# Read-back waited for at attention's first result, and the last experts' first batch prepared during attention

### What is the reference?

```python
# _L3_conv_ref: y is the 7x7 depthwise convolution, relu, batch norm
q = (y @ wq); k = relu(y @ wk); v = (y @ wv)          # per image, tokens h*w = 1024
attn = softmax(q @ k.T * attn_scale)
out = (attn @ v) @ wo

# _L3_ffn_ref
logits = tokens @ router_w.T; probs = softmax(logits)
rw, re = top_k(probs, 2); rw = rw / max(rw.sum(-1), 1e-12)
combine = zeros.at[arange(N), re].set(rw)
out = tokens
for e in range(8):
    out = out + combine[:, e] * (gelu(tokens @ w1[e] + b1[e]) @ w2[e] + b2[e])

# the program's last lines
x = x + _L3_conv_ref(_ln_c(x), ...)
t = _to_tokens(x)
t = t + _L3_ffn_ref(_ln_t(t), ...)    # _ln_t: (v - mean) / sqrt(var + 1e-5)
x = _from_tokens(t, x)
```

### What does the change do?

The wait for the read-back moves from the short stage to DVE's `result(0)` in attention, on a semaphore that the stage's end does not clear. The experts' buffers are allocated ahead of attention. Their clearing, and the statistics and moments of batch 0, are done by DVE in step g = 17 (behind `result(16)`, ahead of the maxima), and the normalised tiles of batch 0 in step 19; GpSimd computes the reciprocal root in between. The expert stage drops these and raises their semaphores itself.

```diff
--- before.py
+++ after.py
@@ -1487,14 +1487,14 @@
         HALF = IMG * IMG // 2
         Y3 = resident("Y3", P, B4, IMG * IMG)
         NEW = IMG - LAST_ROW
+        xn_in = nc.alloc_semaphore(name="xn_in")
         HEAD = LAST_ROW * IMG
 
         with nc.Block() as block:
             @block.sync
             def _(sp):
 
-                sp.dma_start(XN, x6d[:, :, :].rearrange("b (u p) c -> p (b u) c", p=P)).then_inc(sem("xn_in"), 16)
-                sp.wait_ge(sem("xn_in"), 16)
+                sp.dma_start(XN, x6d[:, :, :].rearrange("b (u p) c -> p (b u) c", p=P)).then_inc(xn_in, 16)
 
             @block.vector
             def _(dve):
@@ -1531,6 +1531,27 @@
         nmax = sb2("nmax", P, 2, 2); rsum = sb2("rsum", P, 2, 2); rinv = sb2("rinv", P, 2, 2)
         at = sb2("at", P, 2, 2, IM); atT = sb2("atT", P, 2, NU, P)
         oT = sb2("oT", P, P)
+        NU2, PER = NT, 4
+        NBAT = NU2 // PER
+        G = PER * J
...
+
+        def batch(n):
+            return XN[:, G * n:G * n + G]
+
         S = [psA, psB]
         TB = [psC[:, 0], psC[:, 1], psL[:, 0], psC[:, 0]]
         po = psL[:, 1]
@@ -1543,6 +1564,12 @@
 
         with nc.Block() as block:
 
+            @block.gpsimd
+            def _(pool):
+                pool.wait_ge(sem("var"), 1)
+                nc.gpsimd.tensor_tensor(e_rs[:], e_mv[:, :, 1], e_eps[:], ALU.add).then_inc(sem("vare"), 1)
+                pool.wait_ge(sem("vare"), 1)
+                nc.gpsimd.tensor_tensor(e_rs[:], e_rs[:], e_m8[:], ALU.pow).then_inc(sem("rstd"), 1)
 
             @block.tensor
             def _(pe):
@@ -1693,6 +1720,8 @@
 
                 def result(g):
                     b, u = divmod(g, NU)
+                    if g == 0:
+                        dve.wait_ge(xn_in, 16)
                     dve.wait_ge(sem("rinv"), g + 1)
                     dve.wait_ge(sem("ob"), g + 1)
                     for n in range(2):
@@ -1704,6 +1733,27 @@
                     if g:
                         dve.wait_ge(sem("ob"), g)
                     v.tensor_copy(oT[:], po[:, 0:P]).then_inc(sem("oT"), 1)
+
+                def first_moments():
+                    v.memset(e_b2[:], 0.0)
+                    v.memset(e_m8[:], -0.5)
+                    v.memset(e_eps[:], 1e-5)
+                    v.memset(e_g[:], NEG)
+                    v.memset(e_rep[:], NEG)
+                    for k in (0, 1):
+                        v.memset(e_xT[k][64:P], 0.0)
+                    for n in range(G):
+                        last = v.bn_stats(e_st[:, n, :], batch(0)[:, n, :])
+                    last.then_inc(sem("stats"), 1)
+                    dve.wait_ge(sem("stats"), 1)
+                    for n in range(G):
+                        last = v.bn_aggr(e_mv[:, n, :], e_st[:, n, :])
+                    last.then_inc(sem("var"), 1)
+
+                def first_norm():
+                    dve.wait_ge(sem("rstd"), 1)
+                    for n in range(G):
+                        v.tensor_scalar(e_xn[:, n], batch(0)[:, n, :], e_mv[:, n, 0:1], e_rs[:, n:n + 1], ALU.subtract, ALU.mult)
 
                 project(0)
                 for n in range(2):
@@ -1712,6 +1762,11 @@
                     b, u = divmod(g, NU)
                     if g:
                         result(g - 1)
+                    if g == 2 * NU + 1:
+                        dve.wait_ge(sem("x_done"), 2 * NU)
+                        first_moments()
+                    if g == 2 * NU + 3:
+                        first_norm()
                     if u + 1 < NU:
                         for n in range(2):
                             maxima(g + 1, n)
@@ -1730,28 +1785,8 @@
         next_phase()
 
 
-        NU2, PER = NT, 4
-        NBAT = NU2 // PER
-        G = PER * J
...
         psT, psG = psL[:, 0, :], psL[:, 1, :]
         b2_rows = pack_in[0:1, COL["m2b2"][1]:COL["m2b2"][1] + E * C].rearrange("o (e c) -> (o e) c", e=E)
-
-        def batch(n):
-            return XN[:, G * n:G * n + G]
 
         with nc.Block() as block:
             @block.sync
@@ -1784,7 +1819,6 @@
                     r = J * (u % PER)
                     g.tensor_tensor(XN[:, J * u:J * u + J], e_z[n % 2][:, r:r + J], big[:, :, 0], ALU.add).then_inc(sem("done"), 1)
 
-                root(0)
                 for u in range(NU2):
                     if u % PER == 0 and u // PER + 1 < NBAT:
                         root(u // PER + 1)
@@ -1912,17 +1946,8 @@
                     v.tensor_tensor(e_big[u % 3][:], pairs_ps[u % 3][:].rearrange("p j (e c) -> p j e c", e=E),
                                     bc(e_cw[n % 2][:, r:r + J], 3, C), ALU.mult).then_inc(sem("big"), 1)
 
-                v.memset(e_b2[:], 0.0)
-                v.memset(e_m8[:], -0.5)
-                v.memset(e_eps[:], 1e-5)
-                v.memset(e_g[:], NEG)
-                v.memset(e_rep[:], NEG)
-                for k in (0, 1):
-                    last = v.memset(e_xT[k][64:P], 0.0)
-                last.then_inc(sem("zeroed"), 1)
-                dve.wait_ge(sem("zeroed"), 1)
-                moments(0)
-                norm(0)
+                for name in ("stats", "var", "vare", "rstd", "xn", "zeroed"):
+                    dve.sem_inc(sem(name), 1)
                 skip(0)
                 logits(0)
                 gates(0)
```

More of the change, by code:

```diff
@@ L1533, in build @@
         oT = sb2("oT", P, P)
+        NU2, PER = NT, 4
+        NBAT = NU2 // PER
+        G = PER * J
+        pairs_ps = [psA, psB, psC]
+        e_st = sb2("e_st", P, G, 6); e_mv = sb2("e_mv", P, G, 2); e_rs = sb2("e_rs", P, G)
+        e_m8 = sb2("e_m8", P, G); e_eps = sb2("e_eps", P, G)
+        e_xn = sb2("e_xn", P, G, C)
+        e_xT = [sb2(f"e_xT{k}", P, PER, J * P) for k in (0, 1)]
+        e_d = sb2("e_d", P, G, E); e_g = sb2("e_g", P, G, 14); e_mx = sb2("e_mx", P, G); e_sm = sb2("e_sm", P, G)
+        e_top = sb2("e_top", P, G, 8); e_rep = sb2("e_rep", P, G, 8); e_rest = sb2("e_rest", P, G, 14)
+        e_cw = [sb2(f"e_cw{k}", P, G, E) for k in (0, 1)]
+        e_cwT = sb2("e_cwT", G * E, P)
+        e_b2 = sb2("e_b2", G * E, G, C)
+        e_z = [sb2(f"e_z{k}", P, G, C) for k in (0, 1)]
+        e_h = [sb2(f"e_h{k}", P, 4, J * P) for k in (0, 1)]
+        e_big = [sb2(f"e_big{k}", P, J, E, C) for k in range(3)]
+        o_v = out.rearrange("b (u p) c -> p (b u) c", p=P)
+        def batch(n):
+            return XN[:, G * n:G * n + G]
         S = [psA, psB]
```

### What did one profiled run look like?

The page is one execution under the profiler, slowest core; times in us unless marked ns, Lnnn a source line. Parts: engine busy times, 40 slices in busy tenths (PEclk is TensorE's granted clock), DMA queues, the critical chain, the costliest instruction groups (busy, mean ns, idle before and its releaser), DMA issues. The chain is left out here.

```text
span 3080.1 us, 66922 instructions
## 1 busy us (share of the span) xinstructions
PE 2612.2 (85%) x23264; PEld 2040.5 (66%) x23264; DVE 1966.5 (64%) x8599; ACT 1670.0 (54%) x5755; POOL 869.3 (28%) x1499
## 2 busy tenths in 40 slices
PE   4467888899999999999999999999987787886767
PEld 3355666677777777777777777777766664554656
DVE  5466776777767777777777777777644324555454
ACT  1145665666666666666666666666654323443333
POOL 2233333333333333333333333333321000000444
PEclk9667776788888888888888888888886688998888
DMA  2000000000010000000000100000000001000000
GB/s 103 8 24 18 19 19 19 19 21 22 23 31 19 20 20 19 20 19 20 21 22 25 29 20 19 20 20 19 20 17 10 2 5 26 1 1 1 9 9 12
DMA packets 54048, 59.26 MB, mean 19 GB/s; under 512 B 26576, under 2 KB 45136, under 8 KB 53328
## 3 DMA queue, kind: packets, MB, share of 16 engines
q1 hardware_dynamic: 53712, 54.99, 6.0%
HBM read 42.37 MB, written 4.19 MB: 15 GB/s over the span
## 5 line engine op out<-in xcount | busy, mean ns | idle before, releaser
L1063 ACT ACTIVATE r_wk<-psL 64x16 f32<-64x16 f32 x1024 | 190.0, 186 | 616.8 <-PE psL L1053 599.8
L1077 DVE TENSOR_TENSOR_SCAN r_c<-r_wk 64x24 f32<-64x24 f32 x1024 | 243.1, 237 | 416.0 <-ACT r_wk L1063 408.1
L1052 PEld LDWEIGHTS psL<-r_h,lv 128*64 128x64 f32 x2048 | 233.0, 161 | 346.7 <-DVE r_h L1082 226.8
L1157 PE MATMUL psL<-img,dg 128*128 128x128 f32 x2646 | 451.2, 313 | 0.0
L1052 PE MATMUL psL<-r_h,lv 128*64 128x8 f32 x2048 | 322.8, 230 | 136.3 <-DVE r_h L1082 134.4
L1157 PEld LDWEIGHTS psL<-img,dg 128*128 128x128 f32 x2646 | 376.4, 214 | 13.5 <-issue 3.9
L1054 PE MATMUL psL<-r_h,lv 128*64 128x8 f32 x2048 | 326.0, 232 | 0.0
L1053 PE MATMUL psL<-r_h,lv 128*64 128x8 f32 x2048 | 304.5, 221 | 0.0
L1082 DVE SCALAR_TENSOR_TENSOR r_h<-r_wk,r_tc 64x8 f32<-64x8 f32 x1024 | 197.4, 193 | 110.0 <-ACT r_tc L1068 94.3
L1068 ACT ACTIVATE r_tc<-r_c 64x8 f32<-64x8 f32 x1024 | 215.5, 210 | 87.6 <-DVE r_c L1077 43.7
L1053 PEld LDWEIGHTS psL<-r_h,lv 128*64 128x64 f32 x2048 | 252.6, 171 | 0.0
(11 more groups left out here) (376 smaller groups left out, 6420.9 us busy)
## 6 DMA issues: line engine op xcount, KB each, us to landing
accb<-acc_in SPq DMA_DIRECT2D x64, 512.0 KB, 4.5
a_xy<-a_E SPq DMA_DIRECT2D x512, 16.0 KB, 1.8
W<-pack_in SPq DMA_DIRECT2D x1, 3165.0 KB, 14.0
x6d<-X SPq DMA_DIRECT2D x64, 32.0 KB
out_x<-X SPq DMA_DIRECT2D x32, 64.0 KB, 1.6
X<-x_in SPq DMA_DIRECT2D x1, 1856.0 KB, 18.0
W<-pack_in SPq DMA_DIRECT2D x1, 1331.0 KB, 5.7
X<-x_in SPq DMA_DIRECT2D x1, 192.0 KB
```

Source lines behind the costliest of these rows:

```text
L1052: nc.tensor.matmul(psL[0:64, par, c:c + LB], lv[:, 0], h, start=False, stop=False, skip_group_check=True)
L1063: nc.scalar.activation(o, psL[0:64, par, c:c + 2 * LB].rearrange("p (g b) -> p g b", b=LB), ACT.Tanh).then_inc(sem("r_gi"), 1)
L1077: v.tensor_tensor_scan(r_c3[:, t % 2, :], r_wk[:, 0:24], r_wk[:, 30:54], 0.0, ALU.mult, ALU.add).then_inc(sem("r_c"), 1)
L1157: last = nc.tensor.matmul(o, dg[:, ky * KT + kx], rows[:, :, ky, kx:kx + IMG], start=(n == 0), stop=(n == KT * KT - 1))
```

### How long did it take before?

| what | before |
|---|---|
| median of 3 runs | 3081.92 us |
| lowest, highest run | 3073.76, 3086.57 us |
| profiled execution: time, span | 3081.93, 3080.1 us |
| TensorE busy | 2612.2 us (85%) |
| DVE busy | 1966.5 us (64%) |
| ACT busy | 1670.0 us (54%) |
| GpSimd busy | 869.3 us (28%) |
| mean granted TensorE clock | 0.825 |
| short stage: from the start of DVE's scaling to attention's first weight load | 2538.65 to 2551.64 us |
| attention's last result to the experts' first transposes | 2820.91 to 2830.95 us |

### Did it help?

| what | before | after |
|---|---|---|
| median of 22 runs each | 3080.62 us | 3072.01 us |
| lowest, highest run | 3070.73, 3087.83 us | 3060.9, 3080.34 us |
| profiled execution: span | 3080.1 us | 3073.5 us |
| TensorE busy | 2612.2 us | 2619.6 us |
| DVE busy | 1966.5 us | 1967.8 us |

The account below looks back on a forecast made before the run. The prediction took one chain of waits at the two seams around attention to set the time, all engines but one standing still. Gains 9.0 + 8.4 - 5.7 = 11.7 us: 3081.9 to about 3070 us, range 3061 to 3078.

Parts of the forecast that it names:

- The seam before attention: Between DVE's image scaling and TensorE's attention start: with the read-back's wait gone only the barrier remains, a gain of 9.0 us.
- The wait's new place, attention's first result, costs nothing: At attention's first result, 22.1 us after attention's start: the transfer has landed by then, so the moved wait should cost nothing.
- The seam behind attention: DVE's clearing and first normalised tiles, which TensorE needs, leave this place: a gain of 8.4 us.
- So 4.3 + 1.4 = 5.7 us return: Inside attention: DVE's moved work, 4.8 and 1.9 us, with 0.51 us idle before the maxima, gives back 5.7 us.
- the lower clock: TensorE in attention: the pauses may lower its clock; named as not in the sum, without a size there.
- The rival, 25 us lost to a clock that stays low: After the new pauses TensorE stays at its lower clock for 14 steps: 25 us, 3095 us; chance of slower 0.03.

### Why was the prediction right in the whole and wrong in one term?

The change was forecast to bring 11.7 us and brought 7.4 us (interval 4.6 to 10.2), 6.8 us by the profiled executions counted from the short stage. The main cause of the outcome: the two seams around attention gave 17.9 us (9.5 + 8.4), and attention took 11.3 us of it back, twice the 5.7 us forecast: 5.4 us are the inserted work itself, 4.0 us TensorE's lower clock behind the two pauses that it made, and 1.9 us slower steps behind the image boundaries.

That the time fell inside the range is a weak confirmation. The range of 3061 to 3078 us took in every gain from 2.6 to 19.6 us over the 3080.62 us of before, and the interval of the measured gain leaves out the forecast 11.7 us. It is the terms that have to be judged.

**The seam before attention: right.** Forecast 9.0 us, with the stage's barrier alone left between the scaling and attention; measured 9.3 us at attention's first weight load (12.99 us behind the start of the scaling before, 3.73 us after) and 9.5 us some steps later. All engines had stood behind a barrier for a transfer that nobody needed before the first result. With this part alone the kernel's remainder (the time from the start of the scaling, ahead of attention, to the end; 541.45 us before, 534.66 us after) fell by 10.2 us and its attention steps away from the image boundaries took 7.11 us as before.

**The wait's new place, attention's first result, costs nothing: right.** The transfer landed 12.1 us behind its issue, and the first result came 21.9 us behind attention's start, released by TensorE. The place matters, though: with the wait as DVE's first instruction in attention 3.4 us of the gain were lost.

**The seam behind attention: right.** Forecast 8.4 us, measured 8.4 us (10.04 us from the last result to the first transposes before, 1.62 us after), and it was kept to the end of the kernel.

**"So 4.3 + 1.4 = 5.7 us return": this step failed.** The preparation was to cost attention only that. The rule behind it, DVE's new work less the 0.51 us that it idles there, was good: the two steps that hold the work were longer by 4.2 and 1.2 us, 5.4 us together. But 11.3 us came back (the changed kernel was 9.54 us ahead some steps into attention and 1.74 us behind at its last row maximum). Of the missing 5.9 us, 4.0 us are the two steps behind the pauses, 9.51 and 8.69 instead of 7.11 us. TensorE had nothing to do for 4.80 and 1.80 us, and its granted clock fell from 1.00 to 0.50 each time; behind the first pause the values took 1.97 instead of 1.09 us, behind the second it was the scores that were slow, at 1.06 instead of 0.59 us. That idleness is the cause is shown: with four useless matmuls in the first pause and one in the second the clock stayed at 1.00, both steps took 7.1 us, and the remainder became 3.6 us shorter, in one trace of each; the timed medians cannot show so little. The prediction had named the lower clock and left it out of the sum; the rows of before already held the price, eight transposes at 1.97 instead of 1.09 us after an idle stretch. The Trainium skill says of this, on the page "TensorE: Matmul & The Clock Gate", section "Part 1: The HAM clock gate (the "warmup" mystery)", that the throttled state is the default and that activity releases it; the traces agree, with 0.50 granted behind 4.80 us of idleness and 1.00 when these were filled.

The other 1.9 us are lost at the boundaries between images, where each kernel has a long serial stretch. The step behind it, in which TensorE idles for 3.68 us at a time, took 6.7 to 8.2 us in the different kernels without any difference in code, and its length goes with the granted clock: 6.70 us at 0.90 and 7.73 us at 0.78 in the kernel before, 7.72 us at 0.78 and 8.17 us at 0.67 in the changed one. It is not a fixed price of the change. The first two boundaries took 1.4 us of the lead in the changed kernel and with the read-back's wait moved alone; at the third the first lost 0.4 us more, and the second won 0.8 us back. And with the preparation alone one of these steps took 8.17 instead of 6.70 us ahead of any inserted work. Why the clock falls earlier in one kernel than in another was not found out.

**The rival, 25 us lost to a clock that stays low:** wrong in its length, right in its kind. The clock came back within one step each time.

**What the preparation was worth.** Alone it left the timed kernel where it was (ratio 1.0003, 0.9989 to 1.0016) and made the remainder 3.5 us longer, so that the whole measured gain is that of the read-back: with its wait moved alone the remainder, 531.25 us, was 3.4 us shorter than with both. It was the place, not the amount of work: the same instructions in ten pieces of up to 1.0 us, each where DVE waits 1.12 us for the values anyway, cost nothing, and the kernel was 0.53% faster than before (0.32 to 0.74%) instead of 0.24% (0.15 to 0.33%). With only the clearings taken from DVE and given to GpSimd, the pause of 4.8 us shrank to 1.7 us, both falls of the clock were gone, and the kernel was 0.71% faster (0.55 to 0.86%); its remainder, 527.55 us, lies between those of the changed kernel (534.66 us) and of the spread one (524.14 us), and the intervals of the two overlap, so no lead of this kernel over the spread one is shown.

One thing stays open, in two places: when the clock falls. A pause of TensorE of 1.80 us brought the low clock in the changed kernel and in the one with the first pause filled (steps of 8.69 and 8.73 us) and not in the one with GpSimd's clearing (7.10 us), with the same instructions around it; and behind the image boundaries the clock falls as said. That both have one cause is a guess of mine that no run tests.

### What carries over to other kernels?

Work moved from a seam into a pipelined loop is free only in slots where its engine waits anyway, cut to the length of the slot; put on the chain in one piece it costs its length, and where it starves TensorE it costs the lower clock on top, here 4.0 us on 5.4 us. Look for a wait that a stage's barrier turns into a wait of all engines, and move it to the first use of its data: that gave 9.3 us here for one moved wait. And where single runs spread over more than the effect, count from a common instruction behind the noisy part: the remainder showed differences of 3 to 4 us that the medians could not, once the steps that made them were looked at one by one.

### What did the runs show of the hardware?

- In the changed kernel TensorE's clock fell and rose within a step: 0.50 granted from about 2707 to 2713 us behind 4.80 us of idleness, 1.00 again thereafter; filled with useless matmuls the same stretch ran at 1.00 throughout.
- Idleness of 1.80 us was enough in two kernels (0.50 granted from 2727 to 2730 us in the changed one) and not in another (1.00 throughout). In the changed kernel the fall came only when TensorE had worked again for about 1 us.
- The first step of attention behind an image boundary, with equal code, took 6.70, 7.72 and 8.17 us at a mean granted clock of 0.90, 0.78 and 0.67.
- An fp32 matmul of 128x128 weights and 512 columns shows as two records and took 0.89 us at a granted clock of 1.00.
- GpSimd's clearing of 64x1024 fp32 took 0.95 us, DVE's 0.91 us: for such work the idle engine was as good.
